# Cross-attention and a quantised feed-forward on one core: the passage between the two reordered, loops written out

### What is the reference?

```python
x = x + xattn(layernorm(x), ctx)      # 16 heads of 8; q and k pass an RMS norm; softmax over 64 context tokens
x = x + ffn(layernorm(x))
# ffn: h = fix(x @ w1 + b1)           128 -> 512; fix rounds to multiples of 1/256
#      h = fix(pwl_gelu(fix(h)))      32 straight pieces between -4 and 4
#      out = fix(h @ w2 + b2)         512 -> 128
```

### Which lines change?

Five edits:

1. The loops on SP, POOL, ACT, DVE and PE are written out.
2. `scale_w1`, the scaling of b1 and stages 0 and 1 of `bias_parts` stand on DVE ahead of step -1, stages 2 to 4 behind it. They no longer stand between steps 1 to 3 and 12 to 15.
3. `round_first` moves from ACT to DVE; `residual` of steps 14 and 15 moves from POOL to DVE. POOL keeps `rstd_x2`.
4. On ACT the copies of the first two transposed groups come ahead of the last exponentials, and the unit (0,0) is evaluated right behind the table load; `copy_outT(15)` comes behind it.
5. On DVE and PE the last steps of attention are spread between the first units: `heads_out(15)`, the last residual and the last statistics go into group 0, `norm_x2(15)` into group 1; PE makes both last `scores` before `hidden_first`.

```diff
-            with sp.Fori(1, STEPS // 2 - 1) as j:
+            for j in range(1, STEPS // 2 - 1):
...
-            with sp.Fori(0, GROUPS - 1) as g:
+            for g in range(0, GROUPS - 1):
...
-            with pool.Fori(LOOP_FROM // 2, LOOP_TO // 2) as j:
+            for j in range(LOOP_FROM // 2, LOOP_TO // 2):
...
-            step(STEPS - 1)
+            rstd_x2(STEPS - 3)
             rstd_x2(STEPS - 2)
-            residual(STEPS - 1)
-            rstd_x2(STEPS - 1)
             for gr in range(GROUPS - 1):
                 f_interpolate(gr, 0)
+                if gr == 0:
+                    rstd_x2(STEPS - 1)
                 f_interpolate(gr, 1)
...
-            with act.Fori(LOOP_FROM // 2, LOOP_TO // 2) as j:
+            for j in range(LOOP_FROM // 2, LOOP_TO // 2):
...
             step(last - 1)
+            copy_x2(0)
             copy_parts(last)
-            copy_x2(0)
+            copy_x2(1)
             copy_outT(last - 1)
-            round_first(0)
             for i in range(4):
                 exps(last, i)
-            round_first(1)
+            a.preload_act_table(ACT.Gelu)
+            gelu_low(0, 0)
+            round_hidden(0, 1)
+            gelu_high(0, 0)
             copy_outT(last)
-            a.preload_act_table(ACT.Gelu)
-            copy_x2(1)
-            round_hidden(0, 1)
-            gelu_low(0, 0)
-            gelu_high(0, 0)
-            copy_x2(2)
             gelu_low(0, 1)
             round_hidden(1, 0)
+            copy_x2(2)
...
-            for s in range(-1, 2):
+            scale_w1()
+            setup(v.tensor_scalar(b_rows[:, B_1:B_2], b_rows[:, B_1:B_2], FIX, None, ALU.mult))
+            bias_parts(ffn_bias, 0, "ffn_ready")
+            bias_parts(ffn_bias, 1, "ffn_ready")
+            step(-1, 3)
+            for stage in range(2, 5):
+                bias_parts(ffn_bias, stage, "ffn_ready")
+            for s in range(0, LOOP_FROM):
                 step(s, s % 4)
-            scale_w1()
-            step(2, 2)
-            setup(v.tensor_scalar(b_rows[:, B_1:B_2], b_rows[:, B_1:B_2], FIX, None, ALU.mult))
-            step(3, 3)
-            with dve.Fori(LOOP_FROM // 4, LOOP_TO // 4) as j:
+            for j in range(LOOP_FROM // 4, LOOP_TO // 4):
                 for k in range(4):
                     step(4 * j + k, k)
-            step(12, 0)
-            bias_parts(ffn_bias, 0, "ffn_ready")
...
-            step(15, 3)
+            for s in range(LOOP_TO, STEPS - 1):
+                step(s, s % 4)
+            def residual(s):
+                wait(dve, "attn_ready", s + 1)
+                xs = x_all[:, s * 2 * P:(s + 1) * 2 * P]
+                v.tensor_tensor(xs, xs, attn[:], ALU.add).then_inc(S["x1_ready"], 1)
+            def round_first(c):
+                dve.wait_ge(S[("h_first", "h_proj")[c]], 1)
+                v.tensor_scalar(hz[0][:, GTOK * c:GTOK * (c + 1)], (bank_qk, bank_in)[c], ROUND, None,
+                                ALU.add).then_inc(S[("hz_first", "hz_ready")[c]], 1)
...
-                if gr == 0:
+                if gr == 1:
                     norm_x2(STEPS - 1)
                 f_rise(gr, 1)
                 f_slope(gr, 1)
+                if gr == 0:
+                    heads_out(STEPS - 1)
+                    residual(STEPS - 1)
+                    ln2_statistics(STEPS - 1)
...
-            ln2_statistics(STEPS - 2)
-            norm_x2(STEPS - 2)
+            ln2_statistics(STEPS - 3)
+            copy_parts(STEPS - 1)
+            norm_x2(STEPS - 3)
+            round_first(0)
+            heads_out(STEPS - 2)
+            residual(STEPS - 2)
+            round_first(1)
             f_segment(0, 0)
             f_fraction(0, 0)
-            heads_out(STEPS - 1)
+            ln2_statistics(STEPS - 2)
             f_segment(0, 1)
             f_fraction(0, 1)
-            ln2_statistics(STEPS - 1)
+            norm_x2(STEPS - 2)
...
-            with pe.Fori(LOOP_FROM // 4, LOOP_TO // 4) as j:
+            for j in range(LOOP_FROM // 4, LOOP_TO // 4):
...
             transpose_x2(0)
             transpose_parts(last_step, 0)
+            transpose_x2(1)
             times_v(last_step - 1, 0, (last_step - 1) % 4)
             transpose_parts(last_step, 1)
             times_v(last_step - 1, 1, (last_step - 1) % 4)
+            scores(last_step, 0)
+            scores(last_step, 1)
             pe.wait_ge(S["ffn_ready"], 2)
             pe.wait_ge(S["qk_normed"], STEPS)
-            pe.wait_ge(S["x2_t_copied"], 1)
+            pe.wait_ge(S["x2_t_copied"], 2)
             hidden_first(0)
-            scores(last_step, 0)
-            scores(last_step, 1)
+            out_back(last_step - 1)
             hidden_first(1)
-            out_back(last_step - 1)
+            pe.wait_ge(S["probs_ready"], 4 * STEPS)
+            hidden(0, 1)
             for t in range(2):
                 times_v(last_step, t, last_step % 4)
-            pe.wait_ge(S["probs_ready"], 4 * STEPS)
-            hidden(0, 1)
+            hidden(1, 0)
+            out_back(last_step)
             pe.wait_ge(S["hz_ready"], 1)
-            transpose_x2(1)
-            out_back(last_step)
-            hidden(1, 0)
+            transpose_x2(2)
             hidden(1, 1)
-            transpose_x2(2)
```

More of the change, by code:

```diff
@@ L554, in group @@
                     copy_x2(gr + 3)
-            def round_first(c):
-                act.wait_ge(S[("h_first", "h_proj")[c]], 1)
-                a.activation(hz[0][:, GTOK * c:GTOK * (c + 1)], (bank_qk, bank_in)[c], ACT.Identity,
-                             bias=round_c[:]).then_inc(S[("hz_first", "hz_ready")[c]], 1)
             last = STEPS - 1
             step(last - 1)
+            copy_x2(0)
             copy_parts(last)
-            copy_x2(0)
+            copy_x2(1)
             copy_outT(last - 1)
-            round_first(0)
             for i in range(4):
                 exps(last, i)
-            round_first(1)
+            a.preload_act_table(ACT.Gelu)
+            gelu_low(0, 0)
+            round_hidden(0, 1)
+            gelu_high(0, 0)
             copy_outT(last)
-            a.preload_act_table(ACT.Gelu)
-            copy_x2(1)
-            round_hidden(0, 1)
-            gelu_low(0, 0)
-            gelu_high(0, 0)
-            copy_x2(2)
             gelu_low(0, 1)
             round_hidden(1, 0)
+            copy_x2(2)
             for gr in range(GROUPS):
@@ L801, in _ @@
             ffn_bias = slice(B_1, B_END)
-            for s in range(-1, 2):
-                step(s, s % 4)
-            scale_w1()
-            step(2, 2)
-            setup(v.tensor_scalar(b_rows[:, B_1:B_2], b_rows[:, B_1:B_2], FIX, None, ALU.mult))
-            step(3, 3)
-            with dve.Fori(LOOP_FROM // 4, LOOP_TO // 4) as j:
+            scale_w1()
[6 more added lines that the diff above has]
+            for s in range(0, LOOP_FROM):
+                step(s, s % 4)
+            for j in range(LOOP_FROM // 4, LOOP_TO // 4):
                 for k in range(4):
                     step(4 * j + k, k)
-            step(12, 0)
-            bias_parts(ffn_bias, 0, "ffn_ready")
-            step(13, 1)
-            bias_parts(ffn_bias, 1, "ffn_ready")
-            bias_parts(ffn_bias, 2, "ffn_ready")
-            step(14, 2)
-            bias_parts(ffn_bias, 3, "ffn_ready")
-            bias_parts(ffn_bias, 4, "ffn_ready")
-            step(15, 3)
+            for s in range(LOOP_TO, STEPS - 1):
[8 more added lines that the diff above has]
+                                ALU.add).then_inc(S[("hz_first", "hz_ready")[c]], 1)
             def f_segment(gr, u):
                 n = UNITS * gr + u
+                if n == 0:
+                    dve.wait_ge(S["hz_first"], 1)
                 wait(dve, "hz_ready", n + 1)
```

### Where does the old version spend its time?

How to read it: one execution, slowest core, us unless ns; L and a number is a source line. 1 busy time by engine, 2 the same in 40 slices (tenths; PEclk the granted TensorE clock), 3 DMA queues, 4 the chain that set the end, 5 groups by cost and what they waited for, 6 DMA issues and landing times.

```text
span 220.0 us, 8369 instructions
## 1 busy us (share of the span) xinstructions
PE 186.6 (85%) x3308; PEld 145.8 (66%) x3308; DVE 186.0 (85%) x344; ACT 147.8 (67%) x228; POOL 118.7 (54%) x168
## 2 busy tenths in 40 slices
PE   1277899999999999999987789429999999987784
PEld 0166778888888888888876545218676566764673
DVE  6634758999999899999999648699799999999992
ACT  2021678877778877778877577748688887887421
POOL 7335558667677667687762332034455644456440
PEclk9999999999999999999999999975999999999589
DMA  3372011111011111000000000000011010110103
GB/s 100 89 206 58 21 32 55 51 51 50 25 34 51 51 48 39 23 10 24 3 3 9 3 3 0 0 0 0 12 38 48 0 51 1 50 48 0 51 0 95
DMA packets 14829, 7.86 MB, mean 36 GB/s; under 512 B 1072, under 2 KB 14576, under 8 KB 14800
## 3 DMA queue, kind: packets, MB, share of 16 engines
q1 hardware_dynamic: 14272, 7.20, 11.7%
q10 hardware_dynamic: 528, 0.25, 0.4%
HBM read 5.35 MB, written 2.10 MB: 34 GB/s over the span
## 4 chain that ended last, share of the span: by engine, by line
PE 49%; DVE 22%; issue 11%; POOL 10%; ACT 3%; DMA 2%; SPq 1%; DVEq 0%; POOLq 0%; ACTq 0%
PE bank_o L1012 7%; PE banks_p L982 7%; POOL y_raw L406 5%; PE banks_p L954 5%; PE banks_s L996 5%; DVE banks_p L841 4%; PE bank_o L1022 4%; DVE frac L834 4%; PE banks_p L964 3%; PE banks_s L1119 3%; DVE y_raw L849 3%; DVE act_q L855 3%; PE banks_p L950 2%; PE bank_o L1134 2%; DMA bkv_rep<-in_L_xattn_bkv_dram 2%
## 5 line engine op out<-in xcount | busy, mean ns | idle before, releaser
L406 POOL TENSOR_TENSOR y_raw<-g_lo,y_raw 128x1024 f32<-128x1024 f32 x15 | 35.4, 2363 | 38.7 <-DVE frac L834 37.9
L1134 PEld LDWEIGHTS bank_o<-w,act_q 128*128 128x128 f32 x224 | 30.8, 216 | 5.5 <-DVE act_q L855 4.7
L460 ACT ACTIVATE probs<-banks_s 128x512 f32<-128x512 f32 x64 | 33.0, 609 | 0.9 <-PE banks_s L996 0.9
L1134 PE MATMUL bank_o<-w,act_q 128*128 128x128 f32 x224 | 31.9, 302 | 0.5 <-DVE act_q L855 0.3
L334 POOL TENSOR_TENSOR parts<-qk_hat,parts 128x512 f16<-128x512 f32 x16 | 18.6, 1162 | 23.9 <-DVE parts L644 23.9
L1119 PE MATMUL banks_s<-x2T,w 128*128 128x512 f32 x60 | 30.9, 596 | 0.0
L530 ACT ACTIVATE banks_p<-seg,gelu_hi 128x1024 f32<-128x1024 f32 x16 | 17.9, 1118 | 9.3 <-DVE y_raw L849 9.3
L521 ACT ACTIVATE g_lo<-seg,gelu_lo 128x1024 f32<-128x1024 f32 x16 | 18.4, 1149 | 6.3 <-DVE seg L828 6.3
L982 PE MATMUL banks_p<-ident,parts 128*128 128x128 f16 x256 | 20.1, 222 | 2.9 <-POOL parts L334 1.8
L1012 PE MATMUL bank_o<-probs,v_blk 128*32 128x64 f32 x1024 | 20.7, 222 | 1.0 <-DVE attn L675 1.0
L620 DVE TENSOR_SCALAR xn_all<-x_all,stats,rstd 128x128 f32<-128x128 f32 (+1 forms) x32 | 20.2, 670 | 1.1 <-POOL rstd L328 1.1
(11 more groups left out here) (113 smaller groups left out, 426.1 us busy)
## 6 DMA issues: line engine op xcount, KB each, us to landing
x_all<-in_x_dram SPq DMA_DIRECT2D x16, 128.0 KB, 2.5
c_in<-in_ctx_dram SPq DMA_DIRECT2D x16, 128.0 KB, 2.2
out_dram<-x_all SPq DMA_DIRECT2D x7, 256.0 KB, 2.3
w<-in_L_ffn_w_dram SPq DMA_DIRECT2D x2, 256.0 KB, 3.4
out_dram<-x_all SPq DMA_DIRECT2D x2, 128.0 KB, 1.9
b_rows<-in_L_ffn_b_dram SPq DMA_DIRECT2D x1, 192.0 KB, 3.5
wkv_raw<-in_L_xattn_Wkv_dram ACTq DMA_DIRECT2D x1, 128.0 KB, 3.0
bkv_rep<-in_L_xattn_bkv_dram SPq DMA_DIRECT2D x1, 128.0 KB, 5.2
```

Of the source, the lines that this page charges most:

```text
L406: g.tensor_tensor(y_raw[u][:], g_lo[n % 3][:], y_raw[u][:], ALU.add).then_inc(S[f"gelu{u}_done"], 1)
L460: a.activation(probs[i][:].rearrange("p t g n -> p (t g n)"), bank_s(i), ACT.Exp).then_inc(S["probs_ready"], 1)
L1134: last = t_.matmul(out, act_q[u][:, c, P * t:P * t + P], w2[:, CH // UNITS * u + c, :], start=False, stop=(u == UNITS - 1 and t == GT - 1 ...
```

### What were the times without the change?

| what | value |
|---|---|
| median of 3 runs | 222.16 us (221.98 to 222.17) |
| the profiled execution | 221.93 us, of which 220.0 us from its first to its last instruction |
| busy: PE, DVE, ACT, POOL | 186.6, 186.0, 147.8, 118.7 us |
| mean granted TensorE clock | 0.969 of full |

### Faster or slower?

The edit saved 1.5% of the run time.

The changed kernel takes 218.97 us (median of 4 runs, 218.86 to 219.17) against 222.16: ratio 0.985, interval 0.9824 to 0.9876. In a later measurement the same two kernels gave 219.83 against 221.2, ratio 0.9933 (0.9895 to 0.997). So the changed kernel is faster in both comparisons, by 3.2 and by 1.4 us. The two intervals don't overlap, so the size of the gain isn't settled: between them they reach from 0.7 to 3.9 us. The profiled execution after took 219.01 us (span 217.1), 2.92 less than the one before.

A forecast was written before the change was run, and what follows sets the result against it. No single engine bounds the whole: PE bounds attention, DVE the feed-forward groups, nobody the passage between. The terms +2.4 - 0.4 - 2.2 - 0.5 - 0.65 - 3.6 sum to -4.95, giving 217.2 us, range 215.0 to a little over 220.5.

The forecast's parts named there:

- the start: Before step 0: biases ahead of step -1 wait for their loads and delay the chain, +2.4 us (+1.5 to +4).
- the loops: Attention steps 4 to 11, the eight looped steps: written out, each takes 6.35 instead of 6.62 us, -2.2 together.
- steps 1 to 3: Early attention steps without the scalings on DVE: -0.4 us (0 to -0.5).
- the untouched rest: Feed-forward groups 2 to 7 and the end: not touched, so no change.
- steps 12 to 14: Late attention without bias stages 0 to 4: -0.5 us for half of a PE pause, -0.65 in step 14.
- the passage: From attention's last `copy_parts` to group 2's first rise: fewer DVE waits, 31.4 against 35.00 us, -3.6.
- no DVE wait above 1.5 us: Sign of being right: between the last `copy_parts` and group 2, DVE never waits longer than this.
- about 16.1: At the start: the time in us when the last bias load, b2, lands and releases `scale_w1`.
- free: Bias stages 2 to 4, about 1.8 us, fit into DVE's 3.55 us wait before `mean_square(1)` and cost nothing.
- rival of stalling code: Steps 4 to 11: fetching straight code costs each step a 0.62 us pause on PE, total 224.4; chance 0.12.
- the first wait: After the last `copy_parts`, DVE waits 0.9 us while PE makes the last scores and `hidden_first(0)`.
- PE starts slowly: Around step 0: a longer PE pause delays the clock's rise by one step, 4.1 us more, 221.3; chance 0.1.

The follow-up runs named there:

- after_again: The changed kernel measured again without any edit, beside kernels that alter its start: 219.83 us, ratio 0.9933 to the kernel before.
- memsets_early: The changed kernel with POOL clearing two buffers of V before `lows(0)` instead of behind it: 218.83 us, ratio 0.9833 to the kernel before.
- biases_late: The changed kernel with all of the bias work back in its old places: 216.69 us, ratio 0.9753 to the kernel before.
- straight_only: The kernel before with only its loops written out: 221.44 us, ratio 0.9958 to the kernel before.
- hidden_before_scores: The changed kernel with `hidden_first(0)` ahead of the last scores on PE: 219.04 us, ratio 0.9882 to the kernel before.
- round_before_low: The changed kernel with `round_hidden(0,1)` ahead of `gelu_low(0,0)` on ACT: 219.21 us, ratio 0.9899 to the kernel before.
- nops: The changed kernel with 64 empty instructions ahead of PE's step -2: 219.07 us, ratio 0.9879 to the kernel before.
- loops_back: The changed kernel with its hardware loops put back on all engines: 219.54 us, ratio 0.9882 to the kernel before.

### Why was the prediction right, and which terms were off?

The forecast was 217.2 us in a range from 215.0 to a little over 220.5; the result lies in it, 1.8 above the forecast. The direction was right, and so were the main mechanisms: the wait for the loads, the shorter straight steps, and a passage whose large waits go. Of the 2.03 us by which the sum missed, 0.89 is the start, 0.57 the loops, 0.38 steps 1 to 3 and 0.56 the untouched rest, less 0.37 in steps 12 to 14 and the passage together. Of the signs, "no DVE wait above 1.5 us" failed (2.25), and one of the eight steps took 6.56. The 0.45 us that a measurement was to tell from no change were too few: the two measurements of the change differ by 1.8.

**The start** is the term that was mis-sized most. The step "about 16.1" for the last load's landing was 17.04 in the profiled execution; behind it everything came as worked out: 2.17 us from there to `mean_square(0)` (2.25 predicted, though its terms add up to 2.18), 0.67 given back at `bias_v(0)` (19.81, 3.11 behind the 16.70 of before) and 0.18 lost again on the way to step 1. In after_again, where `scale_w1` starts at 15.97, step 1 comes 2.23 behind the kernel before, near the 2.4 predicted. A landing time that a chain waits for has a spread of its own, here 1.5 us, which belongs in the range. That stages 2 to 4 are "free" was wrong, and held in the sum by luck. Stage 2 alone took 3.02, so that they lasted 4.32 us, more than the cover of 3.55; with a shorter stage 2, in memsets_early, the second mean square comes 0.67 sooner behind the first. That the distance between the two is no longer than in the kernel before (7.64 against 7.65) is because there ACT's square waited for PE, whose pairs took 0.63 to 0.64 up to 21.8 us; in biases_late, where they fall back only from 18.7 to 21.5, it is 6.75.

**Steps 1 to 3.** Removing L806 gave nothing: step 3 is 6.67 where it was 6.69, with PE busy for 6.51 of it and a pause of 0.16 in its scores. The kernel before has one of 0.18 behind the same matmul. I took step 3's excess over step 2 for DVE's work, and 0.13 of it was the edge of the window.

**The loops** gave -1.63 for -2.2, because a straight step is 6.40 and, with its pauses, 6.42 in the mean, not 6.35: I let step 12's 6.29 pull the value down, which is a window cut 0.11 short; from transposes to transposes step 12 took 6.40. That computed values stretch the looped steps was not tested. The rival of stalling code was right that PE pauses for code and wrong on its price, since all pauses in scores together cost 0.97 us here and the kernel before had 1.25 of them.

**Steps 12 to 14** came near what was worked out, step 14 for the reason given (7.28 and 7.26 in straight_only and biases_late, which keep the stages there, against 6.39). In steps 12 and 13 all of the pause of 0.62 went, not half, and that was luck: straight_only and biases_late keep stage 0 there and don't have that pause either, with 6.51 and 6.75 for step 13.

**The passage** matches to 0.1 us, but partly by luck: 1.2 less of work and 0.25 less of gaps make up for 1.35 more of the first wait. DVE's work, 27.24, is 1.2 less than the 28.4 of my sum: `norm_x2` and `f_segment` take 686 and 688 ns in the mean instead of 755 and 736, six each, which is 0.7; the rest may be the overlap of successive instructions, which durations added one by one don't have. The first wait is 2.25, not 0.9, of which 0.81 is the pause and 0.4 is `norm_x2(13)`, which took 0.60, not 1.0; the second is 1.27 for 1.3. `norm_x2(15)` took 2.67 again. Of the edits tried, each that shortened one of the two waits brought another.

**The rest** I had left out. In the tail 16 products take 3.71 us at a mean granted clock of 0.53 instead of 2.83 at 0.71, of which a part comes back behind them; timeline of PE in the changed kernel, then in the kernel before:

```profile
205.93 3.71 PE L1144 MATMUL bank_o<-w,act_q 128*128 128x128 f32 x16 [1.26 <-DVE act_q L856]
```

```profile
209.41 2.83 PE L1134 MATMUL bank_o<-w,act_q 128*128 128x128 f32 x16 [0.34 <-DVE act_q L855]
```

**PE starts slowly**, the third rival, didn't happen: behind an idle of 4.32 us PE's pairs take 0.63 to 0.66 from 20.78 on, but 0.39 at 30.59, still ahead of step 1, as at 27.74 before. The granted clock rises at 25.1, 1.8 later than in the kernel before, which is less than the start's own 3.29.

### What carries over to other kernels?

Work moved into an engine's idle place is only free if its inputs have landed by then: price the landing first, and move the loads together with the work (here 2.1 us, and 4.35 with the clearing moved out of the way). Then hold the result against leaving the work where it was, which here was as fast (ratios 0.9761 and 0.9753). When an edit shortens a wait, follow the time through two more stages before counting it, since the next handover or a lower clock can take it back (0.64 of 0.93 in hidden_before_scores). Written-out loops were worth about 0.2 us a step here (0.05 to 0.2) although they fetch all their code.

### What did the runs show of the hardware?

- A cast on DVE of 64 x 640 values takes 0.47 us when nothing runs on POOL as it starts, 1.31 beside one POOL addition and 3.02 beside that and POOL's clearing of two buffers; it ends 0.3 to 0.4 us behind POOL's work. The Trainium skill (SBUF — State Buffer, Who interferes with whom) has such a cast and a POOL instruction exclude one another for the whole of an instruction; the trace agrees, and `norm_x2(15)`, which ends with POOL's addition both before and after, is the same thing: with 128 values per partition, not 640, it ends 0.1 behind.
- The 8 transposes that open step 15 stand behind an idle of PE in all fourteen traces. They take 1.01 us, at a granted clock of one half, behind idles of 0.70 (round_before_low), 0.98 (memsets_early) and 1.34 (nops), and 0.61 in the other eleven, behind 0.96 to 1.46 (loops_back). So the length of this idle alone doesn't decide whether the clock falls; what does is not shown.
- Straight steps of attention without a pause or a wait are 6.39 to 6.41 us. Group 2 takes 9.24 or 9.25 us at the full granted clock, and 9.89 or 9.90 where a `down` in it runs at half.
